# A one-block vision transformer kernel: a token-major residual stream, and the inner FFN sums as products with diagonal matrices

### What does this kernel compute?

```python
h = patches @ W.T + b                       # 768 -> 256
h = concat([cls_tok, concat([class_token, h]) + pos_embedding])
h = h + attention(layernorm(h))             # q, k, v through a latent of 64; 16 heads of 16; causal; then w_proj
x = layernorm(h)
s = x @ Win + bin_                          # 256 -> M = 64
hid = relu(s[..., None] * W1 + b1)          # 16 inner units for each of the 64
g = einsum("btmh,mh->btm", hid, W2) + b2    # the sum over the inner units
out = h + g @ Wout + bout                   # 64 -> 256
```

### What was edited?

The kernel is rewritten. Tokens lie on the partitions in ten tiles (eight of 128, one of 116, one of 76), and `tok` holds the residual stream for all of them. The patches are now the stationary operand, with the 256 columns of `w_tok` moving, so the product is token-major at once; rows of class tokens are zero in the patches, and a table from memory adds positions, biases and class tokens. All ten tiles of patches and tables have buffers of their own and are loaded without waiting for one another. Attention goes by sixteen units of two images, with latents, queries, keys and values still made for four images at a time. The FFN goes by seven chunks of one or two tiles. The sum over the inner units is eight products per chunk, accumulated in PSUM, with diagonal matrices of `fw2` as the stationary operand; VectorE makes three of the eight inner units in the last three chunks. `b2` is taken through `wout` into the output bias once. All loops are unrolled, and `keep_busy` is gone but for eight products at the start.

```diff
+GI = 4
+UI = 2
+NU = IMAGES // UI
+TOKENS = IMAGES * T
+NT = 10
+TS = [128 * t for t in range(NT - 1)] + [TOKENS - UT]
+TN = [128] * (NT - 2) + [TOKENS - UT - 128 * (NT - 2), UT]
+CHUNKS = [(0,), (1, 2), (3, 4), (5, 6), (7,), (8,), (9,)]
+FRONT = {1: 5, 3: 6, 5: 7, 7: 8, 9: 9}
...
+            pool.tensor_tensor(diag[:], ident.unsqueeze(1).to_broadcast([128, KH, 128]),
+                               fw2.unsqueeze(2).to_broadcast([128, KH, 128]), ALU.mult).then_inc(set_pool, 1)
...
-            def weigh_hidden(q, part, src=hid, dst=hidw, parts=None):
-            def fold_hidden(q):
-            def sum_hidden(q):
-            def token_major(q, dst=h_ps):
-            def h2_transposes(q, dst=h2_ps, src=h2T):
...
+            def add_h(t, src=4):
+                n = TN[t]
+                dve.wait_ge(h_done, t + 1)
+                dve.wait_ge(table_made, t + 1)
+                dve.tensor_tensor(tok[0:n, t, 0, :], tile_in(src, t), tok[0:n, t, 0, :], ALU.add).then_inc(h_made, 1)
...
+            def spread_v(q):
...
+                for i in range(2):
+                    last = dve.tensor_tensor(
+                        Vbd[:, q % 2, 2 * i:2 * i + 2, :, 0:HD],
+                        bank[0:S3 * T, 6 + i, :].rearrange("p (b h d) -> p b h d", b=2, h=HEADS),
+                        block.unsqueeze(1).unsqueeze(3).to_broadcast([S3 * T, 2, HEADS, HD]), ALU.mult)
...
+            def patches(t, ks=range(KC), dst=4):
+                n = TN[t]
...
+                    last = mm(tile_in(dst, t), x_sb[:, t, k, 0:n], w_tok[:, k, :], start=(k == 0), stop=(k == KC - 1))
...
+            def latents(q):
...
+                    mm(lqk_ps, wlat[:, c, 0:2 * LAT], xnT[:, c, toks], start=(c == 0), stop=(c == DC - 1))
...
+                    for i in range(2):
+                        last = mm(lv_ps[64 * i:64 * i + 64, :], wlat[:, c, 2 * LAT:3 * LAT],
+                                  xnT[:, c, q * GT + i * UT:q * GT + (i + 1) * UT], start=(c == 0), stop=(c == DC - 1))
...
+            def queries_keys(q):
...
+                    mm(q_ps[:, c, :], wqk_heads[0:LAT, cols], lat_qk[0:LAT, q, :], start=True, stop=True)
...
+                    last = mm(k_ps[:, c, :], wqk_heads[LAT:128, cols], lat_qk[LAT:128, q, :], start=True, stop=True)
...
+            def values(q):
+                for b in range(2):
+                    for i in range(2):
+                        rows = slice(64 * i, 64 * i + 64)
+                        last = mm(bank[0:S3 * T, 6 + i, b * D:(b + 1) * D],
+                                  lat_v[rows, q, b, :, :].rearrange("p g t -> p (g t)"), wvh[rows, :],
+                                  start=True, stop=True)
...
+            def hidden_sum(i, dst):
...
+                for k in range(KH):
+                    if k == ACT_K and i >= TAIL:
+                        pe.wait_ge(hidd_made, i - TAIL + 1)
+                    last = mm(bank[:, dst, 0:CN[i]], diag[:, k, :], hid[:, i % 2, k, 0:CN[i]],
+                              start=(k == 0), stop=(k == KH - 1))
...
+            def ffn_out(t, i, dst=5):
+                pe.wait_ge(g_made, i + 1)
+                mm(tile_in(dst, t), g[:, TS[t]:TS[t] + TN[t]], wout[:], start=True, stop=True).then_inc(o_done, 1)
...
+            def half(u):
...
+                if u > 0:
+                    y_transposes(u - 1)
+                p_transposes(u)
...
+                if u + 1 < NU:
+                    scores(u + 1)
...
+                attend(u)
...
-            keep_busy(3, 12)
-            ffn_out_product(LAST2, dst=halves_in(1))
-            keep_busy(3, 20)
-            ffn_out_product(LAST, dst=halves_in(6), src=g_last)
...
+            hidden_sum(6, 5)
+            pe.wait_ge(s_kept, 7)
+            ffn_out(9, 6, 6)
```

More of the change, by code:

```diff
@@ L176, in build @@
[L176 to L185, removed]
@@ new lines, in y_in, with yT_in @@
+        def y_in(u):
+            return bank[0:64 + T, 2 * (u % 2) + 1, 0:HEADS * VW].rearrange("p (h d) -> p h d", d=VW)
+        def yT_in(u):
+            return bank[:, 2 * (u % 2), 0:2 * 128].rearrange("p (c n) -> p c n", c=DC)
+        w_in = [sem("w0_in"), sem("w1_in"), sem("w2_in")]
+        x_in = [sem("x%d_in" % t) for t in range(NT)]
+        x0b_in = sem("x0b_in")
+        table_in = [sem("table%d_in" % t) for t in range(NT)]
+        small_sem, att_w_sem, ffn_w_sem = sem("small_sem"), sem("att_w_sem"), sem("ffn_w_sem")
@@ L282, in _ @@
+            for t in range(NT):
+                sp.wait_ge(o_made, t + 1)
+                sp.dma_start(out[TS[t]:TS[t] + TN[t]], tok[0:TN[t], t, 0, :]).then_inc(o_out, 16)
+            sp.wait_ge(o_out, 16 * NT)
         @blk.gpsimd
@@ L444, in hidden @@
-            def hidden(q, part, dst=hid, ks=None):
-                start, stop = part * KH // 2, (part + 1) * KH // 2
-                if part == 0:
-                    act.wait_ge(s_kept, q + 1)
-                    if again(q) and dst is hid:
-                        act.wait_ge(hidw_made, 2 * q)
-                for k in ks or range(start, stop):
-                    last = act.activation(dst[:, k, :], s[:], ACT.Relu, bias=fb1[:, k:k + 1], scale=fw1[:, k:k + 1])
-                if k == stop - 1:
-                    last.then_inc(hid_made, 1)
@@ new lines, in keep_PT, with keep_yT @@
+            def keep_PT(u):
+                act.wait_ge(PT_done, u + 1)
+                if u >= 2:
+                    act.wait_ge(y_done, u - 1)
+                act.activation(PT[:, u % 2, :], PT_in(u), ACT.Copy).then_inc(PT_kept, 1)
+            def keep_yT(u):
+                act.wait_ge(yT_done, u + 1)
+                for c in range(DC):
+                    last = act.activation(yT[:, c, u * UT:(u + 1) * UT].rearrange("p (b t) -> p b t", b=UI),
+                                          yT_in(u)[:, c, :].rearrange("p (b t) -> p b t", b=UI)[:, :, 0:T], ACT.Copy)
+                last.then_inc(yT_kept, 1)
@@ new lines, in keep_xn2T, with keep_s, hidden @@
+            def keep_xn2T(t, src=5):
+                act.wait_ge(xn2T_done, t + 1)
+                act.activation(xn2T[:, :, TS[t]:TS[t] + TN[t]], tileT_in(src, t), ACT.Copy).then_inc(xn2T_kept, 1)
+            def keep_s(i, src=5):
+                act.wait_ge(s_done, i + 1)
+                act.activation(s[:, i % 2, 0:CN[i]], bank[:, src, 0:CN[i]], ACT.Identity,
+                               bias=fbin[:, 0:1]).then_inc(s_kept, 1)
+            def hidden(i, ks):
+                n = CN[i]
+                if 0 in ks:
+                    act.wait_ge(s_kept, i + 1)
+                    if i >= 2:
+                        act.wait_ge(g_done, i - 1)
+                for k in ks:
+                    last = act.activation(hid[:, i % 2, k, 0:n], s[:, i % 2, 0:n], ACT.Relu,
+                                          bias=fb1[:, k:k + 1], scale=fw1[:, k:k + 1])
+                last.then_inc(hid_made, 1)
@@ new lines, in keep_g @@
+            def keep_g(i, src):
+                act.wait_ge(g_done, i + 1)
+                first = TS[CHUNKS[i][0]]
+                act.activation(g[:, first:first + CN[i]], bank[:, src, 0:CN[i]], ACT.Copy).then_inc(g_made, 1)
+            low, high, tail = range(0, 4), range(4, KH), range(0, ACT_K)
+            act.wait_ge(small_sem, 16)
+            keep_xnT(0, 4)
+            keep_xnT(1, 5)
+            keep_lat(0)
+            keep_xnT(2, 5)
+            keep_qk(0)
+            keep_xnT(3, 4)
@@ new lines, in _, with half @@
+            exponentials(0)
+            def half(u):
+                q = u // 2
+                if u % 2 == 0 and q + 1 < NG:
+                    keep_lat(q + 1)
+                if u > 0:
+                    keep_yT(u - 1)
+                keep_PT(u)
+                if u == 0:
+                    keep_xnT(4, 5)
+                if u in (3, 5, 7):
+                    keep_xn2T({3: 0, 5: 1, 7: 2}[u])
+                if u == 10:
+                    keep_g(1, 5)
+                if u in (13, 15):
+                    keep_s({13: 3, 15: 4}[u])
+                if u in (4, 8, 10, 13):
+                    hidden({4: 0, 8: 1, 10: 2, 13: 3}[u], low)
+                if u % 2 == 0 and q + 1 < NG:
+                    keep_qk(q + 1)
+                if u - 1 in FRONT:
+                    keep_xnT(FRONT[u - 1])
+                if u + 1 < NU:
+                    exponentials(u + 1)
+                if u in (8, 9, 11):
+                    keep_xn2T({8: 3, 9: 4, 11: 5}[u])
+                if u in (4, 8, 10, 13):
+                    hidden({4: 0, 8: 1, 10: 2, 13: 3}[u], high)
+                if u in (5, 12, 14):
+                    keep_g({5: 0, 12: 2, 14: 3}[u], 5)
+                if u in (12, 14):
+                    keep_xn2T({12: 6, 14: 7}[u])
+                if u in (3, 7, 9):
+                    keep_s({3: 0, 7: 1, 9: 2}[u])
@@ L516, in _ @@
+            for u in range(NU):
+                half(u)
+            hidden(4, tail)
+            keep_xn2T(8, 4)
+            keep_yT(LAST)
+            keep_g(4, 5)
+            keep_s(5, 6)
```

(321 more changed lines are left out.)

1001 lines of the change are left out of this document (302 added, 699 removed).

### Where does the old version spend its time?

How to read it: one execution, slowest core, us unless ns; L and a number is a source line. 1 busy time by engine, 2 the same in 40 slices (tenths; PEclk the granted TensorE clock), 3 DMA queues, 4 the chain that set the end, 5 groups by cost and what they waited for, 6 DMA issues and landing times.

```text
span 162.8 us, 4197 instructions
## 1 busy us (share of the span) xinstructions
PE 146.2 (90%) x1566; PEld 120.1 (74%) x1566; DVE 111.5 (69%) x290; ACT 84.7 (52%) x206; POOL 68.7 (42%) x94
## 2 busy tenths in 40 slices
PE   6989989999999979998999899989975989889193
PEld 1987767788978967887798778977862878667172
DVE  4156509436881779677957795779589197699993
ACT  3001424453647964796379637963886448433500
POOL 3125032334035563566356635753575041765200
PEclk9999987999999999999999999999998699999759
DMA  5960210000110030012001200100010001000102
GB/s 157 416 224 0 54 59 0 4 2 4 57 52 2 4 107 6 0 40 82 27 0 38 93 15 0 38 0 0 0 38 4 0 2 42 0 0 4 38 0 77
DMA packets 3324, 6.87 MB, mean 42 GB/s; under 512 B 368, under 2 KB 2032, under 8 KB 3312
## 3 DMA queue, kind: packets, MB, share of 16 engines
q1 hardware_dynamic: 2736, 5.46, 9.9%
q10 hardware_dynamic: 576, 1.25, 2.0%
HBM read 5.46 MB, written 1.25 MB: 41 GB/s over the span
## 4 chain that ended last, share of the span: by engine, by line
PE 56%; DVE 22%; ACT 7%; issue 6%; DMA 4%; POOL 1%; SPq 1%; DVEq 1%; ACTq 0%
PE bank L763 10%; PE bank L802 5%; DVE smax L579 5%; PE bank L815 5%; PE bank L719 4%; DMA x_sb<-in_xT 4%; PE bank L834 4%; DVE P L583 4%; DVE st L545 4%; PE bank L753 3%; PE bank L751 3%; PE bank L826 3%; ACT P L415 3%; PE bank L728 3%; PE bank L856 2%
## 5 line engine op out<-in xcount | busy, mean ns | idle before, releaser
L315 POOL TENSOR_TENSOR Vbd<-V,small 114x256 f32<-114x256 f32 x32 | 18.8, 618 | 32.9 <-ACT V L394 25.0
L728 PE MATMUL bank<-x_sb,w_tok 128*128 128x144 f32 x192 | 26.9, 296 | 0.8 <-DMA x_sb<-in_xT 0.5
L728 PEld LDWEIGHTS bank<-x_sb,w_tok 128*128 128x128 f32 x192 | 24.8, 194 | 2.7 <-issue 1.5
L295 POOL TENSOR_TENSOR rstd<-ve,minus_half 76x2 f32<-76x2 f32 x16 | 11.2, 697 | 27.2 <-DVE ve L551 26.6
L302 POOL TENSOR_TENSOR hidw<-hid,small 128x608 f32<-128x608 f32 x13 | 16.0, 1232 | 14.7 <-ACT hid L451 14.7
L451 ACT ACTIVATE hid<-s,small 128x152 f32<-128x152 f32 x52 | 21.9, 518 | 0.0
L545 DVE BATCH_NORM_STATS2 st<-bank 76x6 f32<-76x256 f32 x32 | 12.1, 418 | 14.1 <-PE bank L842 7.6
L763 PE MATMUL bank<-att_w,lat_v 64*114 64x256 f32 x64 | 18.0, 402 | 2.4 <-ACT V L394 2.3
L415 ACT ACTIVATE P<-P 76x304 f32<-76x304 f32 x32 | 13.7, 455 | 12.1 <-DVE P L583 12.1
L579 DVE TENSOR_REDUCE smax<-bank 76x8 f32<-76x304 f32 x32 | 14.1, 461 | 8.1 <-PE bank L790 8.0
L719 PE MATMUL bank<-warm_in 128*128 128x256 bf16 (+1 forms) x94 | 17.2, 337 | 1.2 <-DVE warm_in L518 1.2
(11 more groups left out here) (82 smaller groups left out, 266.5 us busy)
## 6 DMA issues: line engine op xcount, KB each, us to landing
x_sb<-in_xT SPq DMA_DIRECT2D x7, 432.0 KB, 3.3
out<-o SPq DMA_DIRECT2D x7, 152.0 KB, 1.8
ffn_w<-in_ffn_w SPq DMA_DIRECT2D x1, 512.0 KB, 7.4
att_w<-in_att_w ACTq DMA_DIRECT2D x1, 448.0 KB, 6.8
x_sb<-in_xT SPq DMA_DIRECT2D x2, 216.0 KB, 3.6
w_tok<-in_wT ACTq DMA_DIRECT2D x2, 192.0 KB, 3.8
w_tok<-in_wT ACTq DMA_DIRECT2D x1, 384.0 KB, 4.9
out<-o_last SPq DMA_DIRECT2D x1, 152.0 KB, 1.8
```

The source lines that it names most:

```text
L315: last = pool.tensor_tensor(Vbd[:, b, :, :, 0:HD], V3[:, b // 2, b % 2, :].rearrange("p (s a d) -> p s a d", s=STRIPS, a=2), block.unsquee ...
L728: last = mm(dst[:, c, :], w_tok[:, c, k, :], src[:, k, :], start=(k == 0), stop=(k == KC - 1))
```

### How fast was the old version?

| | |
|---|---|
| time, median of three runs (lowest, highest) | 165.95 us (165.12, 166.71) |
| the profiled execution: time, span | 164.61 us, 162.8 us |
| PE busy, share of the span, instructions | 146.2 us, 90%, 1566 |
| DVE busy | 111.5 us, 69%, 290 |
| ACT busy | 84.7 us, 52%, 206 |
| POOL busy | 68.7 us, 42%, 94 |
| chain that ended last, by engine | PE 56%, DVE 22%, ACT 7%, issue 6%, DMA 4% |
| memory read, written | 5.46 MB, 1.25 MB |

### What was predicted before the run?

TensorE was taken to bound the kernel: about 126.7 us of real work plus 26 us around it gave a span near 153 us, and about 3 us more for the median time gave 156 us, range 147 to 166.

### What happened to the run time?

The edit cost 7.6% of the run time.

The kernel got slower: 178.76 us (median of four, 177.75 to 182.08) against 165.82 us of the kernel before on the same chip. The ratio is 1.076, 95% interval 1.068 to 1.084, so about 12.6 us (0.0757 x 165.82). Ratios here compare undisturbed runs alone, so they can differ a little from the ratio of two medians.

What follows compares the result with a forecast made beforehand.

Steps and rivals of the forecast that it cites:

- That TensorE sets the time: Steady stretch: TensorE busy 19.44 of 20 us, VectorE, ScalarE and GpSimd at 10 to 15 us, so TensorE work is counted.
- The price of the new sums: Diagonal sums of the hidden units on TensorE: eight times 1,216 columns at 2.2 ns, adding 21.4 us.
- the halved values: Values alternating between the two row halves: from 18.0 to 9.7 us at 1.18 ns a column (-8.3).
- the transposes that go: Transposes to token-major, 4.9 us, and those of the second residual, another 4.9 us by estimate, removed from TensorE.
- the patches: Patch products on TensorE: 1,536 more columns, adding 3.4 us.
- The value latents: Value latents alternating between two column halves: from 5.8 to about 2.9 us (-2.9).
- the sum of TensorE's work: TensorE's real work without fillers over the whole kernel: from 129.0 to about 126.7 us.
- queries and keys: Queries and keys alternating between the two row halves: from 11.8 to 5.7 us (-6.1).
- The time around the work: Span around TensorE's real work, in the start, the end and stalls: 26 us instead of 33.8.
- The gain: End of the kernel: gain from dropping VectorE's reductions and GpSimd's weighing, and a last piece of 76 tokens, not 152.
- the start: Start of the kernel: finer first loads should start the work earlier; no separate size given.
- The rival that the prediction named: Without fillers, sixteen short softmax rounds stall TensorE about 1.5 us more each, clock drops: 173 us; slower by over 1% 0.17.

### Why was the prediction wrong?

The prediction was 156 us (147 to 166) and faster; the kernel took 178.76 us, 7.6% slower than before. The main cause is the sum over the inner units on TensorE, the engine that already set the pace. Its 112 records are busy 20.4 us. With that sum alone moved to VectorE, and the rest of the rewrite kept, the kernel took 168.47 us and the ratio to the kernel before fell from 1.076 to 1.016 (1.008 to 1.024): about 9.9 of the 12.6 us. With seven of the sum's eight products left out, it took 165.69 us, a ratio of 0.998 (0.991 to 1.005). The second cause is TensorE's clock: products on a zeroed tile in its idle places brought the time to 175.14 us and the ratio from 1.076 to 1.054 (1.047 to 1.062), about 3.5 us.

The prediction had the sum's price right. What failed is what was to pay for it. Point by point:

- **That TensorE sets the time** was right. VectorE, ScalarE and GpSimd lost 25, 10 and 29 us, and the kernel became slower.
- **The price of the new sums** was right: 21.4 us forecast, 20.4 measured. So were the halved values (-8.3 forecast, 18.0 to 9.9 us measured), the transposes that go (-9.8; the two groups had 4.9 and 5.0 us, the second with the 0.6 us that the last group records apart), and the patches (+3.4; 26.9 to 30.5). The value latents gave 1.9 us instead of 2.9. The Trainium skill's page "TensorE: Matmul & The Clock Gate", in "Part 3: Packing small matmuls — row/col tiling", says that products in distinct row or column groups of the array run at the same time; the trace of the values agrees, 18.0 us against 9.9.
- **The step that failed is the sum of TensorE's work, forecast to fall by 2.3 us to 126.7 us.** It rose to 144.4 us. One of its terms was wrong, one was put at nothing without a reason, and the savings that were left could not pay for the sums. First, queries and keys were to fall from 11.8 to 5.7 us, by running in the two row halves of the array in turn. The 11.8 us came from adding two rows (5.6 and 6.2 us) that cover the same time. The timeline of the kernel before shows it (L770 makes the queries, L774 the keys):

```profile
65.60 0.29 PE L770 MATMUL bank<-lat_qk,att_w 64*128 64x152 f32 x1
65.61 0.39 PE L774 MATMUL bank<-lat_qk,att_w 64*128 64x152 f32 x1
65.73 0.29 PE L770 MATMUL bank<-lat_qk,att_w 64*128 64x152 f32 x1
65.84 0.29 PE L774 MATMUL bank<-lat_qk,att_w 64*128 64x152 f32 x1
...
66.10 0.29 PE L774 MATMUL bank<-lat_qk,att_w 64*128 64x152 f32 x1
```

  Records of both lines start 0.01 to 0.1 us apart and last 0.3 to 0.4 us: the two already ran together, from 65.60 to 66.39 us, 0.79 us a group. After the change the same eight records stand from 49.55 to 50.28 us, 0.73 us. Over the whole execution the records of both lines together, which are the readers of the tile `lat_qk`, keep TensorE busy 6.31 us before and 5.95 us after (second number; span, busy PE, PEld and ACT, granted clock, DMA share, GB/s):

```profile
0.00:162.80 162.80, 6.31 (x64) 5.59 (x64) 2.34 (x8) 0.96 0.12 42
0.00:176.00 176.00, 5.95 (x64) 4.51 (x64) 2.36 (x8) 0.94 0.16 58
```

  So 0.4 us was there to gain, and not 6.1. Second, the product of the softmax weights with the values has no term in the forecast, so it was taken as unchanged; it grew from 9.8 to 14.8 us. Which part of its new form costs that (one stationary operand in two is 64 columns wide for 38) was not tried. The scores, with the shape of their records unchanged, grew by 1.9 us, and several smaller groups grew as well; why is not shown, beyond the part that goes with the clock.
- **Part of the rise is the clock, not work.** In the kernel after with products on a zeroed tile in its idle places, where the mean granted clock is 0.99 instead of 0.94, TensorE is busy 152.5 us, of which 15.3 us are such fillers (11.7 and 3.6 us), so its work is about 137.2 us instead of 144.4. Those 7 us of longer records gave back 3.5 us of time. Against the 129.0 us before (mean granted clock 0.96), the rewrite thus adds about 8 us of work: some 19 us for the sums (137.2 less the 118.2 us of the kernel with the sums on VectorE and with fillers), and about 11 us less for everything else. The forecast was 2.3 us less, not 8 more; the largest parts of this gap are the 5.7 us that queries and keys did not give and 4.4 us for the product with the values, which takes 14.2 us with the fillers.
- **The time around the work**, the span less TensorE's busy time without fillers, was to fall from 33.8 to 26 us, and is 31.6. The gain was expected at the end, and there it came: from the last product with the values to the end of the span, the time around the work fell from 18.1 to 9.6 us, although TensorE still waits there for ScalarE's hidden units (4.0 us in two waits ahead of the diagonal products) and the mean granted clock there is 0.85, as low as before (0.87). But the start did not get earlier: the first product of the patches stands at 4.56 us instead of 4.32, and the time around the work in the first 25 us grew from 5.6 to 7.3 us. Between start and end it grew from 10.1 to 14.7 us. The kernel also reads 8.69 MB instead of 5.46, but the trace names only 0.8 us in which TensorE waits for a transfer (0.9 before). The 26 us had no row behind it.
- **The rival that the prediction named**, stalls of 1.5 us in each of sixteen short rounds and a falling clock, to 173 us, describes the smaller part. Its sum does not come out either: sixteen times 1.5 us on top of 156 is 180, without the clock. The clock did fall, which cost about 3.5 us net. Of the 24 us of stalls, the stretch between start and end shows the 4.6 us above; that the measured 178.76 us lies near this rival's figures is luck, since most of the loss is the work of the sums. Stalls show more where TensorE has less to do: with the sums on VectorE and fillers in the idle places (164.48 us) it has 11 us less work than in the kernel before and still ends level with it (0.999, 0.991 to 1.007).

What stays open is which waits between the engines hold that last version back, and what the wider product with the values costs by itself.

### What carries over to other kernels?

Work may be moved onto the engine that sets the time only if more comes off it; here three other engines lost 64 us together, which was worth nothing while it gained 8. Before adding up the rows of two lines, look at a few microseconds of the timeline: rows of products that run together each count the same time, and the saving that they seem to promise has been taken already. And fillers that look like waste can hold the clock up; a rewrite that drops them has to show that its granted clock holds without them.

### What did the runs show of the hardware?

TensorE's granted clock fell from 1.00 to 0.50 in the kernel after at about 32.7 us and came back at about 42.9 us. Ahead of the fall TensorE had been busy 3.75 of the 5 us from 25 to 30 us, and its longest wait was 1.7 us. In the run with fillers, where it was busy 4.98 us of the same 5, the clock stayed at 1.00 there. The kernel before has such a drop too, from about 22.8 to 26.2 us, after a wait of 0.69 us, with TensorE busy 1.31 of the 2 us from 20 to 22 us.

That 1.7 us wait had a cause of its own. VectorE normalized a tile of 128x256 in 1.98 us instead of the 0.40 us that the second layernorm's same instruction takes, while GpSimd built the diagonal matrices. The timelines of VectorE and of GpSimd in the kernel after, with a second such pair ahead of it:

```profile
16.25 0.81 DVE L466 TENSOR_SCALAR xn<-tok,mv,rstd 128x256 f32<-128x256 f32 x1 [0.77 <-POOL rstd L238]
...
29.50 1.98 DVE L466 TENSOR_SCALAR xn<-tok,mv,rstd 128x256 f32<-128x256 f32 x1 [1.00 <-POOL rstd L238]
```

```profile
16.18 0.73 POOL L231 TENSOR_TENSOR tok<-tok 128x256 f32<-128x256 f32 x1
...
29.43 1.90 POOL L275 TENSOR_TENSOR diag<-small 128x1024 f32<-128x1024 f32 x1
```

In both pairs VectorE starts 0.07 us behind GpSimd and ends 0.15 us after it, the longer pair at 31.48 and 31.33 us. The same instruction at 15.10 us, with GpSimd idle at its start, takes 0.38 us. The Trainium skill's page "SBUF — State Buffer", in "Who interferes with whom", says that VectorE and GpSimd share a port pair as an exclusive lock, and that such an instruction of VectorE can be one that needs it; this trace agrees with that, 1.98 us against 0.40 us.
